# Splitting the row scatters of each batch into three groups on GpSimd

### What does this kernel compute?

```python
u = x @ W_in + b_in
x0, x1, v = split(short_conv(u), 3)          # 3 taps per channel
y = causal_fft_conv(v * x1, k, filter_bias) * x0
x = layernorm(x + y @ W_out + b_out)
probs = softmax(x @ gate_w.T); top_w, top_idx = top_k(probs, 4)
h = silu(x @ w1[e]) * (x @ w3[e])            # for each chosen expert e
x = layernorm(x + sum_e top_w[e] * (h @ w2[e]) + shared(x))
```

### What was edited?

The 16 scatters of batch b are issued in three groups of 5, 5 and 6. The first stays at the end of body b + 1. The second comes in body b + 2 after the xT load (or, in the last bodies, after a wait for TensorE or VectorE), the third after the first half of the convolution (or another such wait). The rest of batch 7 follows in the tile stage. Only GpSimd's program changes.

```diff
+GROUPS = (range(5), range(5, 10), range(10, TT * TOPK))
-            def conv_x0(i, q):
-                for c in range(DC):
+            def conv_x0(i, q, halves=range(DC)):
+                for c in halves:
...
                 if two_next(i):
                     round_x(i + 2)
+                elif has_next(i):
+                    pool.wait_ge(pe_u, UC * (i + 2))
+                elif has_this(i):
+                    pool.wait_ge(dve_Y, 2 * (NF * i + 1))
+                else:
+                    pool.wait_ge(pe_gate, i)
+                if not (is0(i) or is1(i)):
+                    scatters(i - 2, q, GROUPS[1])
                 if has_next(i):
-                    conv_x0(i + 1, 1 - q)
+                    conv_x0(i + 1, 1 - q, range(1))
+                elif has_this(i):
+                    pool.wait_ge(pe_y, DC * (i + 1))
+                else:
+                    pool.wait_ge(pe_rank, i)
+                if not (is0(i) or is1(i)):
+                    scatters(i - 2, q, GROUPS[2])
+                if has_next(i):
+                    conv_x0(i + 1, 1 - q, range(1, DC))
                 if two_next(i):
                     rest_x(i + 2)
...
                     pool.sem_inc(pool_seen, 1)
-                    for n in range(TT * TOPK):
-                        if late and n % TOPK == 0:
-                            pool.wait_ge(act_row, TT * (i - 1) + n // TOPK + 1)
-                        scatter(n, 1 - q, row_of(i - 1))
+                    scatters(i - 1, 1 - q, GROUPS[0])
+
+            def scatters(b, q, group):
+                for n in group:
+                    if isinstance(b, int) and b >= B - 2 and n % TOPK == 0:
+                        pool.wait_ge(act_row, TT * b + n // TOPK + 1)
+                    scatter(n, q, row_of(b))
...
             batches(pool, body, 3, B - 3)
+            for n in (1, 2):
+                pool.wait_ge(t_h, 2 * n - 1)
+                scatters(B - 1, (B - 1) % 2, GROUPS[n])
```

More of the change, by code:

```diff
@@ L662, in body @@
                     pool.wait_ge(dve_row, 3 * i)
-                    late = isinstance(i, int) and i >= B - 1
-                    if not late:
+                    if not (isinstance(i, int) and i >= B - 1):
                         pool.wait_ge(act_row, TT * i)
                     pool.sem_inc(pool_seen, 1)
-                    for n in range(TT * TOPK):
-                        if late and n % TOPK == 0:
-                            pool.wait_ge(act_row, TT * (i - 1) + n // TOPK + 1)
-                        scatter(n, 1 - q, row_of(i - 1))
+                    scatters(i - 1, 1 - q, GROUPS[0])
[4 more added lines that the diff above has]
+                    scatter(n, q, row_of(b))
             def scatter(n, q, src):
```

### Where does the old version spend its time?

How to read it: one execution, slowest core, us unless ns; L and a number is a source line. 1 busy time by engine, 2 the same in 40 slices (tenths; PEclk the granted TensorE clock), 3 DMA queues, 4 the chain that set the end, 5 groups by cost and what they waited for, 6 DMA issues and landing times. The chain is left out here.

```text
span 600.7 us, 11663 instructions
## 1 busy us (share of the span) xinstructions
PE 544.0 (91%) x3264; PEld 479.5 (80%) x3265; DVE 482.5 (80%) x1108; ACT 357.9 (60%) x698; POOL 372.0 (62%) x341
## 2 busy tenths in 40 slices
PE   5998698999999999999987589999999999999934
PEld 2677586888888888888875479999999999889933
DVE  5959699998999989999888868665666679889835
ACT  3726183686766678566616526666766757657633
POOL 0363226378686767868475777776676757666761
PEclk9899799999999999999978869999999999999987
DMA  7649110264333334422884846986566699999855
GB/s 244 197 125 365 31 55 22 78 244 135 134 115 105 133 94 143 123 90 86 267 274 145 264 126 184 279 278 186 184 193 191 185 388 312 386 344 375 314 198 201
DMA packets 72369, 117.02 MB, mean 195 GB/s; under 512 B 10006, under 2 KB 54103, under 8 KB 72026
## 3 DMA queue, kind: packets, MB, share of 16 engines
q1 hardware_dynamic: 43114, 62.38, 32.8%
q0 software_dynamic: 21136, 45.76, 22.4%
q10 hardware_dynamic: 8080, 8.41, 4.0%
HBM read 72.86 MB, written 47.87 MB: 201 GB/s over the span
## 5 line engine op out<-in xcount | busy, mean ns | idle before, releaser
L689 POOL DMA_INDIRECT token_parts<-ty,goes x144 | 141.5, 983 | 68.4 <-issue 64.5
L674 POOL DMA_INDIRECT expert_rows<-row,slot x112 | 118.5, 1058 | 51.7 <-issue 31.4
L938 PE MATMUL bank<-w_hi,xtT_hi 128*128 x288 | 88.0, 306 | 2.9 <-DVE xtT_lo L1648 2.9
L940 PE MATMUL bank<-w_hi,xtT_lo 128*128 x288 | 81.7, 284 | 0.0
L939 PE MATMUL bank<-w_lo,xtT_hi 128*128 x288 | 81.5, 283 | 0.0
L1640 DVE SCALAR_TENSOR_TENSOR ta<-bank,xt,tsl 128x128 f32<-128x128 f32 x144 | 43.6, 345 | 33.8 <-ACT tsl L1199 33.8
L843 PE MATMUL bank<-mats,Y 128*128 128x256 f32 x256 | 59.8, 394 | 1.8 <-DVE Y L1407 1.8
L1199 ACT ACTIVATE tsl<-bank 128x256 f32<-128x256 f32 x72 | 27.8, 385 | 56.1 <-PE bank L940 55.8
L938 PEld LDWEIGHTS bank<-w_hi,xtT_hi 128*128 128x128 f32 x288 | 55.3, 192 | 3.9 <-issue 3.6
L730 PE MATMUL bank<-zt,mats 128*128 128x256 f32 x256 | 57.8, 382 | 0.3 <-DVE slot L1545 0.2
L843 PEld LDWEIGHTS bank<-mats,Y 128*128 128x128 f32 x256 | 50.0, 198 | 9.3 <-issue 1.8
(11 more groups left out here) (207 smaller groups left out, 1408.7 us busy)
## 6 DMA issues: line engine op xcount, KB each, us to landing
xt<-expert_rows SPq DMA_DIRECT2D x144, 129.0 KB
row<-token_parts SPq DMA_DIRECT2D x21, 640.0 KB, 6.6
row_last<-token_parts SPq DMA_DIRECT2D x7, 640.0 KB
xT<-in_xT SPq DMA_DIRECT2D x8, 512.0 KB, 4.1
xtok<-in_x SPq DMA_DIRECT2D x8, 512.0 KB, 3.6
w_hi<-in_w POOLq DMA_DIRECT2D x1, 4096.0 KB, 15.9
w_lo<-in_w SPq DMA_DIRECT2D x4, 1024.0 KB, 11.1
xT_hi<-in_xT POOLq DMA_DIRECT2D x7, 512.0 KB, 4.8
```

Source lines behind the costliest of these rows:

```text
L674: pool.indirect_dma_start(out=rows_d, out_offset=bass.IndirectOffsetOnAxis(ap=slot[q][:, n:n + 1], axis=0), in_=src[:, n // TOPK, n % TOPK ...
L689: pool.indirect_dma_start(out=parts_d, out_offset=bass.IndirectOffsetOnAxis(ap=goes[:, q_ * UNROLL + u:q_ * UNROLL + u + 1].bitcast(U32), ...
L938: te_.matmul(ps, x_hi, w_hi, start=first, stop=False)
L940: return te_.matmul(ps, x_lo, w_hi, start=False, stop=last)
```

### How long did it take before?

| | |
|---|---|
| median of 3 runs | 605.14 us (604.37 to 611.28) |
| profiled execution, its time and span | 602.51 us, 600.7 us |
| busy PE / DVE / ACT / GpSimd | 544.0 / 482.5 / 357.9 / 372.0 us |
| one steady batch (174.67 to 210.31 us) | PE busy 35.54 of 35.64 us, GpSimd 27.10 |
| last two bodies and the start of the tiles (320 to 365 us) | PE busy 32.04 of 45.00 us, granted clock 0.77 |

### What did the forecast say?

TensorE was taken to bound the steady batches, with later scatters now holding it up: some 12 us over five batches plus 3 at their end, +15, perhaps more by the clock. Predicted 620 us, 608 to 634 in 8 of 10 cases.

### Faster or slower?

The kernel now needs 3.6% more time.

The changed kernel takes 629.24 us (median of 10 runs, 624.24 to 630.4) against 606.31 us for the kernel before (10 runs, 604.37 to 611.28): a ratio of 1.0358, 95% interval 1.0323 to 1.0394. The prediction was 620 us, 608 to 634.

The account below looks back on a forecast made before the run.

Parts of the forecast that it names:

- TensorE bounds the steady batches: Steady batches: TensorE ends last, repeating about every 36 us almost without idle time; work taken from GpSimd's queue saves nothing there.
- The landing 19.5 to 20.5 us after the projection: Steady batch: projection ends near 197.9 us; after xT load, eleven scatters and half a convolution, data land at 217.4 to 218.4.
- The waits of TensorE, some 12 us in five batches: Last forward matmuls: slots come at 224.6 to 227.2 instead of 223.5, costing 1.1 to 3.7 us per batch.
- The sum of +15 us: Whole kernel: some 12 us over five batches plus about 3 us at the end of the batches.
- some microseconds at a lower granted clock: After each new wait: perhaps some microseconds more at a lower granted clock, on top of the +15.
- 3 were predicted: End of the batches: the last six scatters of batch 5 land about 3 us later, on the chain.
- The way to the other side: Steady batches: VectorE's scale step shrinks, landings come quicker, the loop absorbs the delay; only the tail's 3 us stay, about 608.

### Why was the prediction right, and where a term was off?

**The main cause.** The change is 23 us slower because the refill of the one row buffer waits for the last group of scatters, which is now sent only after the next batch's input projection. ScalarE's row copies wait 24.0 us for landings (0.6 before). Behind them in ScalarE's queue stands the square root of the layer norm, behind that VectorE's slots (the rows' places in the sorted list), and on the slots wait the last forward matmuls: TensorE idles 11.7 us (0.2 before). With three more scatters behind the projection the kernel took 652.56 us, with five fewer 613.39. In two kernels whose additions on GpSimd behind the third group were nearly taken away, a second row buffer alone made 596.55 us out of 617.88. Whether the square root put ahead of the row copies in ScalarE's queue would have saved the wait was not tried.

**TensorE bounds the steady batches, so GpSimd's queue has nothing to give: right.** TensorE was busy 35.64 of 35.74 us in a batch before.

**The landing 19.5 to 20.5 us after the projection: nearly right.** It took 21.2 us (210.49 to 231.67). Five scatters took 7.2 us instead of 6.3, the half convolution 2.8 instead of 2.5, and the data landed 2.6 us after the last issue (2.3 to 3.3 were taken; no row stands behind the 2.3).

**The waits of TensorE, some 12 us in five batches: right.** They were 11.7 us in sum, 0.78 to 3.29 each.

**The sum of +15 us: too small (22.9 by the medians), mostly by the clock.** The prediction left "some microseconds at a lower granted clock" as a perhaps and gave them no number. They are the term that was mis-sized: the four periods from batch 3's forward transform to batch 7's took 159.56 instead of 142.68 us, 16.9 more, of which 10.8 are new waits for the slots and 5.9 the same matmuls taking longer. In three of these periods the granted clock was 0.96 instead of 1.00, and the matmuls took 5.1 us more in all; in the fourth it stayed at 1.00, and they took 0.8 more. The length of a wait does not tell by itself whether the clock falls: here it fell behind waits of 2.34, 3.29 and 2.38 us and not behind 2.95, and with a second row buffer it stayed at 1.00 in all four periods, with waits of 1.66 to 2.47. With 0.9 us more from batch 7's forward transform to the transposes behind it, and 2.7 from there to the first expert matmul (3 were predicted), this makes the +20.5 us of the stage from batch 3's forward transform to the first expert matmul; the rest of the difference between the two profiled executions is mostly their start. That the time still lay within the stated range, 608 to 634, is owed to the width of the range.

**The way to the other side, that VectorE's 1.81 us scale step shrinks and the loop absorbs the delay: half right, and without effect.** That step did shrink, to 0.16 us. But it stands behind the square root, and the time from landing to slots stayed long enough to hold TensorE.

**What the prediction did not see: a second path as long, hidden behind the first.** The later scatters push GpSimd's additions onto VectorE's norm steps. In the change this costs nothing more: with the additions cut and the landing left, the stage took 228.05 us, against 224.24 in the change. But with the landing wait taken away by a second row buffer the kernel still took 621.29 us, where the kernel before took 607.04 with the same buffer; its stage was 7.7 us longer (213.43 against 205.71). With the buffer and the additions cut, the stage was 201.29 us, no longer than the 203.75 of before. That this remainder comes from the additions beside VectorE is shown by their removal together, and in the trace with the second buffer three steps on 128x4 values in front of the slots took 1.02, 2.26 and 1.00 us, where they took 0.17, 0.16 and 0.16 with the additions cut. Which of the additions weighs most was not tried.

### What carries over to other kernels?

Before a producer is spread out in time, look for whoever reuses its buffer: the last piece, not the average, sets when the buffer comes free, and what matters is which work stands behind that wait in the same queue. When a wait is taken away, expect the next path behind it to show; 8 of 23 us came back here, because the two were nearly as long. And where an experiment changes work outside the stage in question, compare the stage, not the total: 617.88 us looked like half a recovery and was none.

### What did the runs show of the hardware?

Some of VectorE's steps on operands in SBUF (the engines' working memory) stand still beside an addition of GpSimd. A step on 128x4 values that takes 0.16 us with the additions nearly taken away ended together with GpSimd's subtraction, after 2.29 us. In the changed kernel, GpSimd's and VectorE's timelines:

```profile
231.55 2.36 POOL L620 TENSOR_TENSOR xT_lo<-xT,xT_hi 128x1024 fp32r<-128x1024 f32 x1
233.87 2.35 POOL L626 TENSOR_TENSOR xtok<-xtok,bout 128x1024 f32<-128x1024 f32 x1
...
231.64 2.29 DVE L1368 SCALAR_TENSOR_TENSOR var<-mdiff,var 128x4 f32<-128x4 f32 x1
233.85 1.27 DVE L1550 TENSOR_TENSOR acc<-bank,x 128x512 f32<-128x512 f32 x2
```

The last line, two instructions with one operand in a PSUM bank, is not stretched beside the other addition (1.27 us; 1.29 with the additions nearly taken away). Nor are the four steps of the norm's statistics, which read SBUF: they took 1.40 us at 228.66, beside GpSimd's addition of 1.29 us, and 1.40 with the additions nearly taken away. The Trainium skill, "SBUF — State Buffer", section "SBUF: two separate sides", says that VectorE and GpSimd share one pair of SBUF ports as an exclusive lock held for a whole instruction, and that a VectorE instruction with two SBUF inputs takes part in it, against a GpSimd instruction that reads SBUF. The trace agrees: the step with two SBUF inputs ended at 231.64 + 2.29 = 233.93, GpSimd's at 231.55 + 2.36 = 233.91.
